# W1 loaded two tiles ahead of x, one split operation a piece, and smaller last pieces, in a three-layer MLP

### What does this kernel compute?

```python
h1 = relu(dot(x, W1.T) + b1)       # x 512 x 12288, W1 256 x 12288, all float32
h2 = relu(dot(h1, W2.T) + b2)      # W2 32 x 256
out = dot(h2, Wout.T) + bout       # Wout 1 x 32
```

### Which lines change?

W1 now runs two tiles ahead. The first transfer holds W1 of two tiles and x of one (512 KB, 384 KB before). The ring is counted in 12 entries of one tile, x and W1 side by side. DVE copies the three tiles of x first and then takes the rest of a piece's W1 in one operation of 768 columns. The last 24 tiles come in 12 pieces of two. A transfer into used entries waits until PE has summed the tiles that used them and two more; ACT no longer waits for PE. PE counts every tile.

```diff
-RING = 4
+LATE_T = 2
+LEAD = 2
+RING = 12
+LATE_ROUNDS = 2
...
-            def free(r, s):
-                g = (r - 1) * RING + s
-                sp.wait_ge(w_lo_ready, g + 1)
-                sp.wait_ge(x_checked, g + 1)
+            def free(r, e, n):
+                sp.wait_ge(tiles_summed[halves - 1], r * RING + (e + n + LEAD - RING))
+                sp.wait_ge(x_checked, r * RING + (e + n + LEAD - RING))
...
-            sp.dma_start(landing[:, 0:H1 + NB], xw[0][:, 0:H1 + NB]).then_inc(tile0_landed, 16)
-            sp.dma_start(raw[:, 0, NB:], xw[1][:, NB:]).then_inc(landed[0], 16)
-            for s in range(1, RING):
+            sp.dma_start(landing[:, 0:LEAD * H1 + NB], xw[0][:, 0:LEAD * H1 + NB]).then_inc(head_landed, 16)
+            sp.dma_start(raw[:, NB:T * XW], xw[1][:, NB:]).then_inc(landed[0], 16)
+            for s in range(1, slots):
+                if s == slots - 1:
+                    sp.wait_ge(tiles_summed[halves - 1], LEAD)
                 load(0, s)
-            with sp.Fori(1, rounds - 1) as r:
-                for s in range(RING):
-                    free(r, s)
+            with sp.Fori(1, early) as r:
+                for s in range(slots):
+                    free(r, s * T, T)
                     load(r, s)
...
+            for k in range(LATE_ROUNDS * late_slots - 1):
+                s = k % late_slots
+                free(early + k // late_slots, s * LATE_T, LATE_T)
+                sp.dma_start(entries(s * LATE_T, LATE_T), late_xw[k]).then_inc(late_landed[s], 16)
+            free(rounds - 1, RING - LATE_T, LATE_T)
+            sp.dma_start(raw_x(RING - LATE_T, LATE_T),
+                         late_xw[LATE_ROUNDS * late_slots - 1].rearrange("p (t c) -> p t c", t=LATE_T)[:, :, 0:NB]
+                         ).then_inc(late_landed[late_slots - 1], 16)
...
+            def multiply(r, e):
+                pe.wait_ge(tiles_ready, r * RING + (e + 1))
+                x = x_r[:, e * NB:(e + 1) * NB]
+                at = (e - LEAD) % RING * H1
+                for m in range(halves):
+                    for w in (w_lo, w_hi):
+                        last = nc.tensor.matmul(h1_ps[:, m, :], w[:, at + m * P:at + (m + 1) * P], x,
+                                                start=False, stop=False, skip_group_check=True)
+                    last.then_inc(tiles_summed[m], 1)
...
             def take(r, s):
+                e = s * T
                 dve.wait_ge(landed[s], r * 16 + 16)
-                round_x(s, 0).then_inc(tiles_ready, 1)
-                round_x(s, 1)
-                dve.wait_ge(w_hi_ready, r * RING + (s + 2))
-                rest_of_w(s, 0).then_inc(tiles_ready, 1)
-                rest_of_w(s, 1)
-                round_x(s, 2).then_inc(tiles_ready, 1)
-                rest_of_w(s, 2).then_inc(w_lo_ready, 1)
+                round_x(e).then_inc(tiles_ready, 1)
+                round_x(e + 1).then_inc(tiles_ready, 1)
+                round_x(e + 2)
+                dve.wait_ge(w_hi_ready, r * RING + (e + T + LEAD))
+                rest_of_w(e, T).then_inc(tiles_ready, 1)
+
+            def take_late(r, s):
+                e = s * LATE_T
+                dve.wait_ge(late_landed[s], r * 16 + 16 * (1 - early))
+                round_x(e).then_inc(tiles_ready, 1)
+                round_x(e + 1).then_inc(tiles_ready, 1)
+                dve.wait_ge(w_hi_ready, r * RING + (e + LATE_T + LEAD))
+                rest_of_w(e, LATE_T)
...
+            def split_and_check(r, e, n, column):
+                nc.scalar.activation(w_of(w_hi, e, n), raw_w(e, n), ACT.Copy).then_inc(w_hi_ready, n)
+                low = raw_x(e, n).bitcast(U16).rearrange("p t (c h) -> p t c h", h=2)[:, :, :, 0]
+                nc.scalar.activation(x_of(low_copy, e, n), low, ACT.Copy,
+                                     accum_out=low_sums[:, bass.ds(column, 1)]).then_inc(x_checked, n)
...
             def take(r, s, slots_reused=True):
                 act.wait_ge(landed[s], r * 16 + 16)
-                if slots_reused:
-                    act.wait_ge(groups_summed[halves - 1], r * RING + (s - (RING - 2)))
...
```

More of the change, by code:

```diff
@@ L19, with bass_three_layer_mlp @@
 AX_X = mybir.AxisListType.X
-def bass_three_layer_mlp(nc: bass.Bass, xw, consts, out, H1, H2):
+def bass_three_layer_mlp(nc: bass.Bass, xw, late_xw, consts, out, H1, H2):
     groups = xw.shape[0] - 1
-    rounds = groups // RING
+    rounds = groups * T // RING
+    early = rounds - LATE_ROUNDS
+    slots, late_slots = RING // T, RING // LATE_T
+    checks = early * slots + LATE_ROUNDS * late_slots
     halves = H1 // P
     blocks = NB // P
-    XC = T * NB
-    XW = T * (NB + H1)
+    XW = NB + H1
     with ExitStack() as ctx:
@@ L41, in sem @@
             return ctx.enter_context(nc.semaphore(name))
[L43 to L51, removed]
+        landing = sb("landing", [P, LEAD * H1 + RING * XW])
+        first_w = landing[:, 0:LEAD * H1]
+        raw = landing[:, LEAD * H1:]
+        x_r = sb("x_r", [P, RING * NB], F32R)
+        w_hi = sb("w_hi", [P, RING * H1], F32R)
+        w_lo = sb("w_lo", [P, RING * H1], F32R)
+        low_copy = sb("low_copy", [P, RING * NB], BF16)
+        low_sums = sb("low_sums", [P, checks])
         low_sum = sb("low_sum", [P, 1])
@@ L72, in bass_three_layer_mlp @@
         bout_sb = held[0:blocks, at + blocks + 1:at + blocks + 2]
-        landed = [sem(f"landed{s}") for s in range(RING)]
-        tile0_landed = sem("tile0_landed")
+        landed = [sem(f"landed{s}") for s in range(slots)]
+        late_landed = [sem(f"late_landed{s}") for s in range(late_slots)]
+        head_landed = sem("head_landed")
         consts_landed = sem("consts_landed")
@@ L81, in bass_three_layer_mlp @@
         w_hi_ready = sem("w_hi_ready")
-        w_lo_ready = sem("w_lo_ready")
         x_checked = sem("x_checked")
-        groups_summed = [sem(f"groups_summed{m}") for m in range(halves)]
+        tiles_summed = [sem(f"tiles_summed{m}") for m in range(halves)]
         h1_ready = [sem(f"h1_ready{m}") for m in range(halves)]
@@ L99, in bass_three_layer_mlp, with entries, raw_x, raw_w @@
         block = ctx.enter_context(nc.Block())
[L101 to L114, removed]
+        def entries(e, n=1):
+            return raw[:, e * XW:(e + n) * XW]
+        def raw_x(e, n=1):
+            return entries(e, n).rearrange("p (t c) -> p t c", t=n)[:, :, 0:NB]
+        def raw_w(e, n=1):
+            return entries(e, n).rearrange("p (t c) -> p t c", t=n)[:, :, NB:]
+        def x_of(tensor, e, n=1):
+            return tensor[:, e * NB:(e + n) * NB].rearrange("p (t c) -> p t c", t=n)
+        def w_of(tensor, e, n=1):
+            return tensor[:, e * H1:(e + n) * H1].rearrange("p (t c) -> p t c", t=n)
         def inexact_flag(eng):
@@ L121, in _ @@
         def _(sp):
-            def free(r, s):
-                g = (r - 1) * RING + s
-                sp.wait_ge(w_lo_ready, g + 1)
-                sp.wait_ge(x_checked, g + 1)
+            def free(r, e, n):
+                sp.wait_ge(tiles_summed[halves - 1], r * RING + (e + n + LEAD - RING))
+                sp.wait_ge(x_checked, r * RING + (e + n + LEAD - RING))
             def load(r, s):
-                sp.dma_start(raw[:, s, :], xw[r * RING + (s + 1)]).then_inc(landed[s], 16)
-            sp.dma_start(landing[:, 0:H1 + NB], xw[0][:, 0:H1 + NB]).then_inc(tile0_landed, 16)
-            sp.dma_start(raw[:, 0, NB:], xw[1][:, NB:]).then_inc(landed[0], 16)
-            for s in range(1, RING):
+                sp.dma_start(entries(s * T, T), xw[r * slots + (s + 1)]).then_inc(landed[s], 16)
+            sp.dma_start(landing[:, 0:LEAD * H1 + NB], xw[0][:, 0:LEAD * H1 + NB]).then_inc(head_landed, 16)
[3 more added lines that the diff above has]
+                    sp.wait_ge(tiles_summed[halves - 1], LEAD)
                 load(0, s)
-            with sp.Fori(1, rounds - 1) as r:
-                for s in range(RING):
-                    free(r, s)
+            with sp.Fori(1, early) as r:
+                for s in range(slots):
+                    free(r, s * T, T)
                     load(r, s)
[L139 to L145, removed]
+            for k in range(LATE_ROUNDS * late_slots - 1):
[6 more added lines that the diff above has]
+                         ).then_inc(late_landed[late_slots - 1], 16)
             sp.dma_start(held[:], consts).then_inc(consts_landed, 16)
@@ L154, in _ @@
                     sp.sem_inc(g_free, -1)
-                    sp.dma_start(raw_w0, xw[g][:, XC + (T - 1) * H1:]).then_inc(g_landed, 16)
-                    sp.dma_start(raw[:, 0, :], xw[g + 1]).then_inc(g_landed, 16)
+                    sp.dma_start(first_w.rearrange("p (t c) -> p t c", t=LEAD),
+                                 xw[g].rearrange("p (t c) -> p t c", t=T)[:, T - LEAD:, NB:]).then_inc(g_landed, 16)
+                    sp.dma_start(entries(0, T), xw[g + 1]).then_inc(g_landed, 16)
                 sp.wait_ge(out_stored, 16)
@@ L207, in _ @@
```

(75 more changed lines are left out.)

### What does the profiler show before the change?

One profiled execution on the slowest core, in us unless ns is written; L12 is line 12 of the kernel. 1 busy time (PEld: TensorE's weight loads), 2 busy tenths in 40 slices (PEclk: granted clock), 3 DMA queues, 4 the chain that ended last, 5 costly groups with the idle time before them and its releaser, 6 DMA issues.

```text
span 100.3 us, 1570 instructions
## 1 busy us (share of the span) xinstructions
PE 94.7 (94%) x416; PEld 70.3 (70%) x416; DVE 72.6 (72%) x199; ACT 76.7 (76%) x101; POOL 0.2 (0%) x4
## 2 busy tenths in 40 slices
PE   5939999999999999999999999999999999999971
PEld 1327787777777778777777777777777787787830
DVE  1147877887777877788777777778877777778841
ACT  5148888988878887898878887889878887889720
POOL 0000000000000000000000000000000000000000
PEclk9999999999999999999999999999999999999998
DMA  2999999999999999999999999999999999994000
GB/s 31 415 430 437 430 423 415 437 423 426 415 415 437 423 426 415 415 437 423 423 419 415 437 423 423 423 412 437 419 423 423 415 437 419 423 430 194 0 0 7
DMA packets 4905, 37.81 MB, mean 377 GB/s; under 512 B 676, under 2 KB 680, under 8 KB 936
## 3 DMA queue, kind: packets, MB, share of 16 engines
q1 hardware_dynamic: 4904, 37.79, 90.5%
HBM read 37.79 MB, written 0.00 MB: 377 GB/s over the span
## 4 chain that ended last, share of the span: by engine, by line
PE 90%; DMA 5%; DVE 1%; ACT 1%; issue 0%; SPq 0%; ACTq 0%
PE h_ps L181 89%; DMA landing<-xw 5%; PE h_ps L194 1%; ACT h L305 1%; DVE x_r L237 0%; SPq L131 0%; PE y_ps L201 0%; DVE h L271 0%; DVE y L275 0%; ACTq L304 0%
## 5 line engine op out<-in xcount | busy, mean ns | idle before, releaser
L181 PE MATMUL h_ps<-x_r,w_lo 128*128 128x512 f32 x192 | 76.1, 396 | 1.6 <-DVE x_r L237 1.6
L181 PE MATMUL h_ps<-x_r,w_hi 128*128 128x512 f32 x192 | 75.4, 393 | 0.0
L237 DVE CAST x_r<-landing 128x512 fp32r<-128x512 f32 x96 | 37.9, 423 | 14.6 <-DMA landing<-xw 14.6
L181 PEld LDWEIGHTS h_ps<-x_r,w_lo 128*128 128x128 f32 x192 | 36.0, 187 | 17.0 <-DVE x_r L237 5.8
L299 ACT ACTIVATE low_copy<-landing 128x1536 bf16<-128x1536 uint16 x32 | 47.0, 1468 | 0.0
L240 DVE TENSOR_TENSOR w_lo<-landing,w_hi 128x256 fp32r<-128x256 f32 x96 | 37.8, 421 | 4.9 <-ACT w_hi L297 2.8
L181 PEld LDWEIGHTS h_ps<-x_r,w_hi 128*128 128x128 f32 x192 | 36.1, 188 | 5.5
L297 ACT ACTIVATE w_hi<-landing 128x768 fp32r<-128x768 f32 x32 | 27.1, 848 | 16.1 <-DMA landing<-xw 16.1
L299 ACT ACTIVATION_READ_ACCUMULATOR low_copy<-landing (+1 forms) x32 | 6.0, 187 | 0.0
L173 PE MATMUL h_ps<-zeros 128*128 128x512 bf16 x10 | 3.3, 493 | 0.0
L256 DVE TENSOR_TENSOR w_lo<-landing,w_hi 128x256 fp32r<-128x256 f32 x1 | 0.4, 425 | 3.5 <-ACT w_hi L309 3.5
(11 more groups left out here) (13 smaller groups left out, 2.0 us busy)
## 6 DMA issues: line engine op xcount, KB each, us to landing
landing<-xw SPq DMA_DIRECT2D x30, 1152.0 KB, 8.6
landing<-xw SPq DMA_DIRECT2D x1, 1024.0 KB, 8.4
landing<-xw SPq DMA_DIRECT2D x1, 896.0 KB, 5.1
landing<-xw SPq DMA_DIRECT2D x1, 384.0 KB, 3.4
held<-consts SPq DMA_DIRECT2D x1, 36.0 KB, 8.2
out<-y SPq DMA_DIRECT2D x1, 2.0 KB
```

Source lines behind the costliest of these rows:

```text
L181: last = nc.tensor.matmul(h1_ps[:, m, :], of_tile(w, s, t, m), x_r[:, s, t * NB:(t + 1) * NB], start=False, stop=False, skip_group_check=True)
L237: return nc.vector.tensor_copy(x_r[:, s, t * NB:(t + 1) * NB], raw_x(s, t, 1))
```

### How long did it take before?

| what | value |
|---|---|
| time, median of 3 runs | 102.12 us (101.93 to 102.24) |
| time of the profiled execution | 102.07 us |
| its span | 100.3 us |
| PE busy | 94.7 us (94%), granted clock 0.996 |
| DVE busy, ACT busy | 72.6 us, 76.7 us |
| the 16 DMA engines' share of the span (data queue) | 90.5%, 37.79 MB |
| idle time of DVE at the cast of x, ended by a transfer | 14.6 us in 32 waits |
| idle time of the weight loads (PEld), ended by the cast of x | 5.8 us in 23 waits |
| a matmul's own duration | 396 and 393 ns (they overlap) |
| a full piece, issue to landing (queueing included) | 1152 KB, 8.6 us |

### Faster or slower?

The kernel needs nearly the same time, 0.45% more.

| | before | after |
|---|---|---|
| time, median of 13 runs each | 102.06 us (101.93 to 102.24) | 102.53 us (102.19 to 102.90, and one of 106.13) |
| ratio to before, 95% interval | 1 | 1.0045 (1.0034 to 1.0056) |
| profiled execution, its span | 102.07 us, 100.3 us | 102.71 us, 100.8 us |

The changed kernel is 0.45% slower, about half a microsecond. Executions more than 1.5% above the fastest of their kernel, here the one of 106.13 us, are left out of every ratio.

A forecast was written before the change was run, and what follows sets the result against it. It took the saturated transfers (424 GB/s, 2.78 us a piece) to pace the main loop, PE close behind; 0.4 to 0.5 us regained at the end less 0.31 us late start left 0.1 to 0.2 us gain: 102.0 us, range 101.3 to 103.1.

The forecast's parts named there:

- the gain at the end: Last 24 tiles: PE, about a tile behind, gains 0.02 us a tile at full pace, 0.4 to 0.5 us in all.
- The late start: Before PE's first tile: 128 KB more W1 ahead of the first full piece costs 0.31 us at 424 GB/s.
- the last landing stays, since the bytes stay: End of kernel: the last piece's landing stays at 92.45 us; from there PE could end about 0.7 us earlier.
- A reading: PE's whole stream: 88.88 us for 384 matmuls, read as 231 ns each.
- The strongest way to the slower side: Main loop: transfers wait for PE, 0.2 us spare; 0.5 us more need costs 0.1 us a piece, about 104.3 us.

### Why was the prediction wrong?

**The main cause: PE's stream of matmuls starts about 0.3 us later, and the gain at the end that was to pay for it did not come.** Two tiles of W1 ahead instead of one put 128 KB more in front of the first full piece, for whose landing PE's first tile waits. That tile moved from 6.86 to 7.14 us in the changed kernel, and at the 73rd tile PE was still 0.27 us late (74.10 against 73.83 us), because the transfers were saturated in both kernels and every landing kept the shift. In each kernel tried with two tiles ahead PE started at 7.14 to 7.22 us, in each with one tile ahead at 6.79 to 6.91 us. With the new wait of the transfers undone the changed kernel took 102.44 us (PE from 7.19 us, an unbroken stream of 88.80 us). With the lead and the split put back as well it took 102.15 us (from 6.89 us, stream 88.94 us), which is the kernel before, ratio 1.0000 (0.9985 to 1.0014). So 0.2 to 0.3 of the half microsecond goes with the lead and the split: the medians differ by 0.29 us, the two ratios by 0.21%, and their intervals overlap a little. The later start itself is the lead's, since PE's first tile is released by the landing that the 128 KB delay. Whether the split has a part in the stream's 0.14 us is not shown: in the second kernel two landings came late behind instruction fetches. That kernel also leaves out the last tile's W1, 128 KB, which its trace shows room for.

In the profiled execution of the changed kernel itself a late landing stopped PE at 88.6 us, so there an earlier start alone would not have ended it earlier.

**The late start was foreseen, and its size was right.** The prediction had 0.31 us from 128 KB at 424 GB/s; the traces have 0.28 to 0.35 us.

**The step that failed: that the last landing stays, since the bytes stay, and that the pieces of two at full pace therefore give 0.4 to 0.5 us back.** The pace was right. From the 73rd to the 85th tile PE took 10.88 us, 11.09 before; from the 85th tile to the last matmul it took 10.67 us in a kernel with only the last twelve tiles in small pieces, 10.86 before. Together that is 0.4 us, had both come at once. But the last data landed at 93.56 us instead of 92.43 us, 1.13 us later: 0.69 us behind a fetch of instructions, 0.14 us in one landing, at 74.6 us, behind packets of up to 924 ns, and about 0.3 us from rows of 6 KB, 0.03 us a piece. So over the last twelve tiles PE lost 0.46 us, and its stream ended 0.24 us longer than before instead of 0.4 us shorter.

The fetch: 8 KB of instructions were read at 85.95 us, and one of the running transfer's 16 parts was done 0.8 us behind the others. The piece landed 2.57 instead of 1.88 us after the last one, and PE lost 0.40 us. Its head start over the landings was gone, and from there it went at their pace. Four other kernels with 24 tiles in small pieces also showed fetches in the last rounds. In three of them (six instructions fewer on SyncE; the wait undone; the lead and the split put back as well) PE's stream was 0.5 us longer, 0.08 us shorter and 0.06 us longer than before; in the fourth (one tile ahead, the wait kept) the transfers faltered already in the middle. With the wait undone, only the last twelve tiles in small pieces and a fetch that came too late to matter, the stream was 0.13 us shorter than before, and the start 0.35 us later. The prediction took landings as even because those of the kernel before were; it did not ask what the new loops would fetch.

**A reading.** The prediction divided PE's 88.88 us by 384 matmuls; the row lists 382, so 233 ns each and not 231. Over tiles 73 to 84 it was 231 ns, so the gain it worked out for the end stands.

**A piece that was not in the sum.** The time outside the span (time less span, mean over the runs) was 1.79 us before and 1.86 us after. It was 1.92 us with the wait undone, 1.98 us where only the last twelve tiles were in small pieces, and 2.26 us with pieces of three to the end. That is 0.07 us of the changed kernel's loss, and about 0.2 of the 0.42 us that the kernel with the wait undone and twelve tiles in small pieces lost. What it consists of wasn't tried.

**The strongest way to the slower side was not the one that came.** The prediction named the wait of a transfer for PE's count. It does shorten the queue, from 8.6 to 5.6 us between issue and landing, but in the kernel before the wait alone took 102.04 us, ratio 0.9988 (0.9968 to 1.0007), and undoing it in the changed kernel brought 0.09 us, less than the intervals tell apart. It leaves little to spare, though: with one tile of lead and small pieces, the wait kept, the transfers fell to 341 GB/s in places and six executions took 104.22 to 108.18 us. Why that combination starves and the wait alone does not stays open. Over all kernels tried, 15 of 61 executions with the wait took more than 104 us, and none of 133 without it; six of the 15 are that combination. What the other nine spent it on is not shown, since none of them was profiled.

**The sum.** In the profiled executions, 102.71 against 102.07 us: 0.28 us later start, 0.24 us longer stream, 0.12 us outside the span (102.71 less 100.81, against 102.07 less 100.28). The medians differ by 0.47 us.

**What stays open:** which engine's program is fetched. It is probably not SyncE's: with six instructions fewer on SyncE the fetch came at 86.21 us all the same (102.49 us), and with sixteen more in the kernel before none came (102.09 us).

### What carries over to other kernels?

Where transfers are saturated from end to end, bytes moved ahead of the first use are paid in full: here 128 KB made every landing up to the 73rd tile come 0.27 to 0.28 us later, and an engine that waits for the landings cannot win that back while they keep their pace. The same bytes in all do not mean the same last landing: in the changed kernel it came 1.13 us later. Before a gain at the end is booked, see whether the new loops make engines fetch instructions there; here landings behind a fetch came up to 0.69 us late. A shorter queue can be free at one place (102.04 us with the wait alone) and ruinous at another (104.22 us and more with one tile of lead and small pieces), so look at the time from issue to landing and at single long executions as well as at the median.

### What did the runs show that was not expected?

- A landing behind a fetch of 8 KB came 0.69 us late where the last pieces were small. Eight such fetches fell among data in six kernels, and in seven a packet of 507 to 766 ns starts within 0.02 us of the fetch's end. The landings behind them came 0.1 to 0.7 us late, except in the kernel whose transfers had already faltered. The Trainium skill says in "Runtime: NRT & Kernel Launch", section "Instruction fetch mechanics", that the sequencer fetches the next instructions through its own DMA queue and that the cost of crossing into the next block is "mostly hidden". What the fetching engine paid no run here shows; for the data that were moving the cost was not hidden, with 534 ns for a packet that otherwise takes 236 ns.
- Rows of 6 KB moved a little slower than rows of 9 KB: 768 KB each 1.88 us, where 424 GB/s would give 1.85 us. It is an effect of 0.03 us a piece, and about 0.3 us over the last 24 tiles.
- Where a transfer waits for PE's count some packets took longer, mostly 1.6 to 2 us after an issue: 20 above 450 ns in the kernel before with the wait alone, where they cost nothing in the median, and none in the kernel before.
